# Picking the chosen expert's 64 columns by predicated copies in place of weighted products and a tree of sums

## What was changed

The down-projection weights are laid out so that expert e stands in slot -e mod 8, whose three bits are then the low bits of the rank value that the argmax already computes. ScalarE copies the four low slots (256 columns) of each tile from PSUM to SBUF, and VectorE overwrites them with the four high slots where the top bit is set. Two more predicated copies, over all eight tiles at once, halve 256 columns to 128 and 128 to 64. GpSimd then adds the bias, multiplies by the probability and adds the residual, each on 128x512. The bias is picked by a 0/1 matrix, in one matmul with its high and low parts stacked. ScalarE copies the bias out of PSUM. The weights are loaded by 16 transfers in place of 2. The diff is cut to its core; renamed setup tiles, semaphores and the setup of the bias weights are left out.

```diff
-        down_b_hi = sb("down_b_hi", [P, GT * D], fp32r)
-        down_b_lo = sb("down_b_lo", [P, GT * D], fp32r)
+        down_b_parts = sb("down_b_parts", [P, GT * D], fp32r)
...
+        first = sb("first", [P, GT], int32)
+        slot_bits = sb("slot_bits", [P, GT, 3], int32)
+        bit_values = sb("bit_values", [P, 3], int32)
+        chosen = sb("chosen", [P, 2, GT, EXPERTS])
...
-        picked = sb("picked", [P, GT, EXPERTS * D])
+        setup = sb("setup", [P, GT, EXPERTS * D])
...
+        survivors = setup[:, :, 0:EXPERTS // 2 * D]
+        bias_tok = setup[:, :, 4 * D:5 * D]
+        biased = setup[:, :, 5 * D:6 * D]
+        weighted = setup[:, :, 6 * D:7 * D]
...
+        def slot(e):
+            return -e % EXPERTS
...
# SyncE: one load per expert
-                ffn_loads += [(down_raw[:, c, :].rearrange("p (e d) -> p e d", e=EXPERTS), wd_v[c])]
+                for e in range(EXPERTS):
+                    ffn_loads += [(down_raw[:, c, slot(e) * D:(slot(e) + 1) * D], wd_v[c][:, e, :])]
...
# GpSimd
-                if ffn:
-                    add_pair(0)
-                    add_pair(1)
                 if runs(i, LAG_CONV):
                     inverse_root(eng, 1, i)
                 if ffn:
-                    add_pair(2)
-                    add_pair(3)
...
                     wait_taken(eng, "down_bias", i)
+                    eng.wait_ge(narrowed, 2 * g + 2)
+                    G.tensor_tensor(biased[:, :, :], survivors[:, :, 0:D], bias_tok[:, :, :], ALU.add)\
+                        .then_inc(picks_taken, 1)
+                    eng.wait_ge(picks_taken, g + 1)
+                    eng.wait_ge(prob_ready, g + 1)
+                    G.tensor_tensor(weighted[:, :, :], biased[:, :, :], over_last(top_prob[:, :], D), ALU.mult)\
+                        .then_inc(weighted_ready, 1)
+                    eng.wait_ge(weighted_ready, g + 1)
...
-                    G.tensor_tensor(result[:, :, :], expert_out[:, :, :], base[:, :, :], ALU.add)\
+                    G.tensor_tensor(result[:, :, :], weighted[:, :, :], tiles_of(h_all, g), ALU.add)\
                         .then_inc(result_ready, 1)
...
# ScalarE
+                def low_slots(*which):
+                    for t in which:
+                        if ffn:
+                            group = i - LAG_FFN
+                            if t == 0 and (not isinstance(group, int) or group > 0):
+                                eng.wait_ge(picks_taken, group)
+                            job = f"expert{t}"
+                            wait_full(eng, job, i)
+                            S.activation(survivors[:, t, :], bank[BANK_OF[job]][:, 0:EXPERTS // 2 * D], ACT.Copy)\
+                                .then_inc(low_copied, 1)
...
-                later_windows(6, 7, 8, 9)
+                later_windows(6, 7)
+                low_slots(0)
+                later_windows(8, 9)
+                low_slots(1)
                 if ffn:
                     wait_full(eng, "weights_ch", i)
-                    S.activation(weight_ch[:, :], bank[3][:, 0:P], ACT.Copy).then_inc(free[3], 1)
+                    S.activation(chosen_ch[:, :], bank[3][:, 0:P], ACT.Copy).then_inc(free[3], 1)
+                low_slots(2)
...
# after the two Tanh of phase_k and phase_q
+                if ffn:
+                    wait_full(eng, "down_bias", i)
+                    if not isinstance(g, int) or g > 0:
+                        eng.wait_ge(picks_taken, g)
+                    S.activation(bias_tok, bank[2][:, :].rearrange("p (t d) -> p t d", t=GT), ACT.Copy)\
+                        .then_inc(free[2], 1)
+                low_slots(3, 4)
...
# Sin twice, warm Gelu
                 if conv and not early(i):
                     copy_out(eng, conv_ch[:, :], "conv", i)
+                low_slots(5)
+                if conv and not early(i):
                     copy_residual()
+                low_slots(6, 7)
+                if conv and not early(i):
                     if not isinstance(i, int) or i > 0:
                         square(1, i)
...
# VectorE
-                wait_full(eng, job, i)
-                V.tensor_tensor(picked[:, t, :].rearrange("p (e d) -> p e d", e=EXPERTS),
-                                bank[BANK_OF[job]][:, :].rearrange("p (e d) -> p e d", e=EXPERTS),
-                                over_last(weight[:, t, :], D), ALU.mult).then_inc(free[BANK_OF[job]], 1)
+                eng.wait_ge(low_copied, GT * g + t + 1)
+                half = EXPERTS // 2 * D
+                eng.sem_inc(pick_begun, 1)
+                V.copy_predicated(survivors[:, t, :], slot_bits[:, t, 0:1].broadcast_to([P, half]),
+                                  bank[BANK_OF[job]][:, half:2 * half]).then_inc(free[BANK_OF[job]], 1)
+
+            def narrow(eng, i):
+                g = i - LAG_FFN
+                wait_taken(eng, "expert7", i)
+                for n in range(2):
+                    width = EXPERTS // 4 * D >> n
+                    if n:
+                        eng.wait_ge(narrowed, 2 * g + 1)
+                    eng.sem_inc(pick_begun, 1)
+                    V.copy_predicated(survivors[:, :, 0:width],
+                                      slot_bits[:, :, n + 1:n + 2].broadcast_to([P, GT, width]),
+                                      survivors[:, :, width:2 * width]).then_inc(narrowed, 1)
...
+                    V.tensor_tensor(slot_bits[:, :, :], over_last(first[:, :], 3),
+                                    bit_values[:, :].unsqueeze(1).broadcast_to([P, GT, 3]),
+                                    ALU.bitwise_and).then_inc(bits_ready, 1)
+                    V.tensor_tensor(chosen[:, :, :, :],
+                                    ranked[:, :, :].unsqueeze(1).broadcast_to([P, 2, GT, EXPERTS]),
+                                    over_last(first[:, :], EXPERTS).unsqueeze(1).broadcast_to([P, 2, GT, EXPERTS]),
+                                    ALU.is_equal).then_inc(chosen_ready, 1)
...
-                    V.tensor_tensor(weight[:, :, :], chosen[:, :, :], over_last(top_prob[:, :], EXPERTS),
-                                    ALU.mult).then_inc(weight_ready, 1)
-                    eng.wait_ge(weight_ready, g + 1)
-                    chain(V.tensor_copy(weight_parts[:, 0, :, :].bitcast(fp32r), weight[:, :, :]))
-                    V.tensor_tensor(weight_parts[:, 1, :, :], weight[:, :, :], weight_parts[:, 0, :, :],
-                                    ALU.subtract).then_inc(weight_split, 1)
...
-                    V.tensor_tensor(base[:, :, :], tiles_of(h_all, g),
-                                    bank[2][:, :].rearrange("p (t d) -> p t d", t=GT), ALU.add)\
-                        .then_inc(free[2], 1)
...
                 picks(7)
+                if ffn:
+                    narrow(eng, i)
...
# TensorE
-                    T.matmul(bank[2][:, :], weight_ch[:, :], down_b_hi[:, :], start=True, stop=False)
-                    T.matmul(bank[2][:, :], weight_ch[:, :], down_b_lo[:, :], start=False, stop=True)\
+                    T.matmul(bank[2][:, :], chosen_ch[:, :], down_b_parts[:, :], start=True, stop=True)\
                         .then_inc(full[2], 1)
```

More of the change, by code:

```diff
@@ L188, in build @@
         ranked = sb("ranked", [P, GT, EXPERTS])
-        first = sb("first", [P, GT])
-        chosen = sb("chosen", [P, GT, EXPERTS])
+        first = sb("first", [P, GT], int32)
+        slot_bits = sb("slot_bits", [P, GT, 3], int32)
+        bit_values = sb("bit_values", [P, 3], int32)
+        chosen = sb("chosen", [P, 2, GT, EXPERTS])
         exps = sb("exps", [P, GT, EXPERTS])
@@ L193, in build @@
         top_prob = sb("top_prob", [P, GT])
-        weight = sb("weight", [P, GT, EXPERTS])
-        weight_parts = sb("weight_parts", [P, 2, GT, EXPERTS])
-        weight_ch = sb("weight_ch", [P, P], fp32r)
-        picked = sb("picked", [P, GT, EXPERTS * D])
[L199 to L202, removed]
-            .rearrange("p (k o) -> p k o", k=KSIZE)
[L204 to L212, removed]
+        chosen_ch = sb("chosen_ch", [P, P], fp32r)
+        setup = sb("setup", [P, GT, EXPERTS * D])
+        down_raw = setup[:, 0:2, :]
+        down_b_raw = setup[:, 2, :]
+        norm = setup[:, 3, 0:3 * P]
+        conv_rows = setup[0:D, 4:6, :].rearrange("p t c -> p (t c)")[:, 0:KSIZE * D]\
+            .rearrange("p (k o) -> p k o", k=KSIZE)
+        edge_diff = setup[0:D, 6, 0:KSIZE * 2 * EDGE].rearrange("p (k e) -> p k e", k=KSIZE)
+        x_start_f = setup[:, 6, 2 * P:2 * P + TILES]
+        kq_raw = setup[:, 7, 0:P]
+        up_raw = setup[:, 7, P:P + HIDDEN]
+        x_float = setup[:, 7, P + HIDDEN:2 * P + HIDDEN]
+        survivors = setup[:, :, 0:EXPERTS // 2 * D]
+        bias_tok = setup[:, :, 4 * D:5 * D]
+        biased = setup[:, :, 5 * D:6 * D]
+        weighted = setup[:, :, 6 * D:7 * D]
         result = sb("result", [P, GT, D])
@@ L231, in build @@
         s_query_zero = sem("s_query_zero")
+        s_bit_values = sem("s_bit_values")
```

(69 more changed lines are left out.)

## What the kernel has to compute

```python
# h: 16,384 tokens (64 x 256) x 64 channels, float32
def _L0_ffn_ref(x, W1, b1, Wg, bg, Wd, bd):
    xf = x.reshape(-1, orig_shape[-1])
    H = jax.nn.gelu(xf @ W1 + b1, approximate=False)          # 64 -> 256
    probs = jax.nn.softmax((H @ Wg + bg) / TEMP, axis=-1)     # 8 experts
    assign = jnp.argmax(probs, axis=-1)
    out = jnp.zeros_like(xf)
    for e in range(Wd.shape[0]):
        y = H @ Wd[e] + bd[e]
        sel = (assign == e)[:, None]
        out = out + jnp.where(sel, probs[:, e:e + 1] * y, 0.0)
    return out.reshape(orig_shape)
h = _L0_tok_ref(x, L0_tok_emb, L0_tok_W, L0_tok_b)      # 9 embedding rows gathered per token, then a 576 -> 64 product
h = h + _L0_attn_ref(_layernorm(h), ...)                # phase-feature attention over 256 positions, cumulative sums
h = h + _L0_ffn_ref(_layernorm(h), ...)
```

## Baseline

| | |
|---|---|
| median of three executions | 665.21 us |
| profiled execution: span | 661.4 us |
| PE busy | 577.5 us (87%) |
| DVE busy | 561.0 us (85%) |
| POOL busy | 442.8 us (67%) |
| ACT busy | 360.0 us (54%) |

### One profiled run, no edit

How to read it: one execution, slowest core, us unless ns; L and a number is a source line. 1 busy time by engine, 2 the same in 40 slices (tenths; PEclk the granted TensorE clock), 3 DMA queues, 4 the chain that set the end, 5 groups by cost and what they waited for, 6 DMA issues and landing times.

```text
span 661.4 us, 10684 instructions
## 1 busy us (share of the span) xinstructions
PE 577.5 (87%) x3268; PEld 395.7 (60%) x3268; DVE 561.0 (85%) x1064; ACT 360.0 (54%) x595; POOL 442.8 (67%) x436
## 2 busy tenths in 40 slices
PE   3777799998999999898999999899999989887865
PEld 2445375756757575666757475676657566555544
DVE  3266789999999999999899999999998999997872
ACT  1545684755646475664647475564647566454230
POOL 6464536769586876859587776958687680917356
PEclk9999999999999999999999999999999999998898
DMA  5741313040323214031322304032231400000000
GB/s 153 207 144 29 116 43 103 17 113 30 87 72 85 74 25 134 0 104 54 87 71 58 100 16 118 25 87 71 71 88 32 127 3 14 1 16 1 16 17 16
DMA packets 32889, 43.42 MB, mean 66 GB/s; under 512 B 24423, under 2 KB 24679, under 8 KB 32871
## 3 DMA queue, kind: packets, MB, share of 16 engines
q0 software_dynamic: 10240, 37.76, 19.9%
q1 hardware_dynamic: 22630, 5.43, 3.5%
HBM read 38.98 MB, written 4.19 MB: 65 GB/s over the span
## 4 chain that ended last, share of the span: by engine, by line
POOL 31%; PE 25%; issue 20%; DVE 19%; ACT 3%; DMA 2%; POOLq 1%; DVEq 0%
POOL window L419 15%; PE bank L1002 5%; POOL add L446 4%; POOL add L448 4%; DVE scaled L736 4%; POOL rstd L435 3%; PE bank L1050 3%; PE bank L972 3%; PE bank L948 3%; PE bank L982 2%; DVE normed L739 2%; POOL key_lo L461 2%; DVE normed L738 2%; PE bank L1091 2%; DVE query_lo L713 2%
## 5 line engine op out<-in xcount | busy, mean ns | idle before, releaser
L419 POOL DMA_INDIRECT window<-in_emb,start x128 | 140.7, 1100 | 41.7 <-issue 39.7
L1002 PE MATMUL bank<-down_hi,act_hi 128*128 128x512 f32 x256 | 108.7, 425 | 22.8 <-DVE picked L751 22.2
L435 POOL TENSOR_TENSOR rstd<-variance,minus_half 128x8 f32<-128x8 f32 x32 | 53.9, 1686 | 96.7 <-DVE variance L730 96.7
L501 ACT ACTIVATE window_t<-bank 128x512 f32<-128x512 f32 (+1 forms) x156 | 87.4, 594 | 33.5 <-PE bank L972 33.4
L1002 PE MATMUL bank<-down_hi,act_lo 128*128 128x512 f32 x256 | 101.9, 398 | 0.0
L1002 PE MATMUL bank<-down_lo,act_hi 128*128 128x512 f32 x256 | 101.7, 397 | 0.0
L972 PE MATMUL bank<-ident,window 128*128 128x128 f32 (+1 forms) x640 | 93.3, 279 | 6.7 <-DMA window<-in_emb,start 3.7
L751 DVE TENSOR_TENSOR picked<-bank,weight 128x512 f32<-128x512 f32 x128 | 86.7, 688 | 12.5 <-PE bank L1002 7.8
L446 POOL TENSOR_TENSOR add<-picked 128x512 f32<-128x512 f32 x64 | 88.4, 1381 | 7.9 <-DVE picked L751 7.9
L972 PEld LDWEIGHTS bank<-ident,window 128*128 128x128 f32 (+1 forms) x640 | 75.8, 144 | 21.7 <-DMA window<-in_emb,start 4.4
L1002 PEld LDWEIGHTS bank<-down_hi,act_hi 128*128 128x128 f32 x256 | 48.5, 190 | 53.0 <-issue 38.4
(11 more groups left out here) (148 smaller groups left out, 1165.7 us busy)
## 6 DMA issues: line engine op xcount, KB each, us to landing
out_h<-result SPq DMA_DIRECT2D x16, 256.0 KB
window<-in_emb,start POOLq DMA_INDIRECT x128, 3.9
picked<-in_wd SPq DMA_DIRECT2D x2, 256.0 KB
picked<-in_bd SPq DMA_DIRECT2D x16, 2.0 KB
picked<-in_conv_w SPq DMA_DIRECT2D x1, 144.0 KB
conv_wt<-in_conv_w SPq DMA_DIRECT2D x1, 128.0 KB
picked<-in_w SPq DMA_DIRECT2D x2, 64.0 KB
x_rows<-in_x SPq DMA_DIRECT2D x1, 64.0 KB, 1.9
```

What stands on the lines that cost most here:

```text
L419: eng.indirect_dma_start(out=window[:, t, 0:WINDOW], out_offset=None, in_=emb, in_offset=bass.IndirectOffsetOnAxis(ap=start8[:, t:t + 1], ...
L435: G.tensor_tensor(rstd[s][:, :], variance[s][:, :], minus_half[:, :], ALU.pow)\
L501: S.activation(window_t[0:rows, k, half * HALF:(half + 1) * HALF], bank[BANK_OF[job]][0:rows, :], ACT.Copy).then_inc(free[BANK_OF[job]], 1)
L1002: last = T.matmul(bank[b][:, :], a[:, k, cols], w[:, k, :], start=(k == 0 and n == 0), stop=(k == 1 and n == 2))
```

## Measured

The kernel now needs 6.3% more time.

The changed kernel took 707.17 us, the median of four executions (706.17 to 707.63), against 664.8 us for the kernel before (663.7 to 665.94, now also four executions): a ratio of 1.0635, 95% interval 1.0616 to 1.0655. It is slower by 42 us. The profiled execution's span is 704.4 us, where it was 661.4 us.

A forecast was written before the change was run, and what follows sets the result against it. PE and VectorE, neither full, were taken to hold each other up, with some 2.5 us an iteration to be had. Taking 0.6 us an iteration (8 over thirteen), plus 2 from draining, less 1.5 for the last tile, gave 656 us, 642 to 672.

The forecast's parts named there:

- The largest step that failed: PE in the steady loop: the forecast listed waits and work and gave no term to a change of PE's clock.
- The second step that failed: From the end of expert 7 to the transposes: 8.9 us against about 7, with the normalisation's 1.79 us staying.
- The sum: Whole kernel: 0.6 us off an iteration, 8 over thirteen, 2 from the draining end, less 1.5 for the last tile.
- That VectorE and PE hold each other up: Loop of 37.7 us: PE busy for 35.0, VectorE for 34.8, neither full; at most some 2.5 us to be had.
- the wait of 1.45 us before expert 7: PE's wait until VectorE has taken tile 5; it should vanish, as query_lo's two instructions get shorter.
- The subtraction query_lo: On VectorE, beside two pairs of sums that go: the 4.61 us of its two instructions fall to about 2.5.
- The rates: On VectorE: a pick falls from 0.69 to about 0.42 us; the two narrowing copies take about 1.9 us.
- The fear that predicated copies would take twice that: VectorE's picks and narrowing copies: part of the strongest way to the other side, predicated copies taking twice the assumed rate.
- The strongest way to a slower kernel: Slow predicated copies, or a bank waiting for ScalarE's table loads and fixed order: 1 us more an iteration, 675 us; slower 0.25.
- The idea itself: The whole change in the loop: a gain of 0.6 us an iteration; faster had a chance of 0.62.

The follow-up runs named there:

- a kernel whose wait was 2.8 us: The changed kernel with its two narrowing copies cut to 2 columns of each tile; 670.6 us, ratio 1.008 to the kernel before.
- the kernel before with more work for VectorE: The kernel before plus three predicated copies of 512 columns on VectorE behind the pick of tile 7; 730.09 us, ratio 1.0971.

## Review

### Why the prediction was wrong

The main cause of the 42 us: the way over VectorE to the next features became longer, so that PE stands still for 3.07 us in one piece where it stood for 1.07, and with that its clock falls from 2.4 to 1.2 GHz for nearly 7 us in nine of the eleven iterations between 104 and 544 us and for about half of that in the other two. The way is longer because the two narrowing copies (2.23 us) now stand in it, and because GpSimd's last three operations of a group, each on 128x512, run beside VectorE's normalisation and stretch it by 2.5 us, where GpSimd's sums stretched it by 1.7 before. With those three operations held back until the normalisation was done, and nothing else changed, the kernel took 646.0 us in place of 707.17; with the narrowing copies cut to two columns a tile it took 670.6 us; and with PE merely kept busy through its wait, 679.79 us.

The forecast was 656 us, in 642 to 672.

- The largest step that failed: no term of the sum held the clock. The page of before shows it at 9 tenths or more all through the loop, with waits of 1.45 us and less, and the forecast let it stay so. In the changed kernel 0.50 was granted in a part of every one of these iterations. With PE's wait filled by matmuls the kernel took 679.79 us, so the clock is 27 of the 42 us: without it the changed kernel is 2.4% slower than before and not 6.4%.
- The second step that failed: the way from the last expert's last matmul to the features' transposes was counted as 8.9 us, and it is 10.2 us (444.88 to 455.06); before it was 7.0. The forecast let GpSimd's three operations keep the normalisation as slow as it was, its multiplication at 1.79 us. Before, the collision cost 1.1 us on the multiplication, 0.4 on the cast and 0.1 on the subtraction (1.79, 0.85 and 0.82 us against 0.68, 0.43 and 0.69 undisturbed), 1.7 us in all. After the change it is nothing on the multiplication, but 0.74 us on a copy of 8 columns, 0.72 on the cast and 1.08 on the subtraction, 2.5 us in all. That is 0.8 of the 1.3 us, and the longer copies are another 0.3.
- The sum does not follow from its own terms. The way behind expert 7 was to grow by 1.9 us (8.9 less 7) and expert 7 to come 1.7 us earlier, which makes an iteration 0.2 us longer; the forecast called that "most of" the gain and took 0.6 us off instead. Over thirteen iterations that alone is about 10 us. Measured at full clock, with PE's wait filled, the way grew by 3.1 us and the rest of the iteration shrank by 2.2 us (from 30.7 to 28.5), so an iteration was 0.9 us longer.
- That VectorE and PE hold each other up, and that PE's waits are what the change can move, was right. That the wait of 1.45 us before expert 7 would vanish was right too. The subtraction query_lo, attention work that stands on VectorE ahead of that wait, fell from 4.61 to 1.40 us, where 2.5 was forecast. But the casts ahead of it rose from 0.86 to 2.44 us, because GpSimd's subtraction key_lo (1.3 us) now meets them instead; together 5.47 became 3.84 us.
- The rates were near. A pick, VectorE's choice between the two halves of a tile, was to take 0.42 us and took 0.45; the two narrowing copies were to take 1.9 us and took 2.2. The fear that predicated copies would take twice that did not come true.
- The strongest way to a slower kernel was given as 675 us, 1 us more an iteration, from slow copies or banks that wait for ScalarE. PE waited for a pick for 0.2 us in 440. What the kernel lost came through VectorE, GpSimd and the clock, 3.1 us an iteration.
- The idea itself was worth more than was forecast. An iteration without the collision is 36.18 us, against 37.75 before: 1.6 us, where 0.6 was taken.

The Trainium skill, page "SBUF — State Buffer", section "Who interferes with whom", says that VectorE and GpSimd share a port pair, that a VectorE instruction with two inputs in SBUF, or a copy or cast in a two-port mode, contends with GpSimd, that the loser waits for a whole instruction, and that one with at most one SBUF input outside those modes does not. The traces agree: the copy, the cast and the subtraction were stretched by 0.7 to 1.1 us, about one GpSimd operation of 1.3 us or part of it, while the masking of the scores, which reads one input from PSUM, took 0.68 us beside GpSimd and 0.67 us without. The copy of 8 columns ended 0.04 us after the GpSimd operation that it met. The multiplication, with both inputs in SBUF, began 0.13 us ahead of a GpSimd operation and took its undisturbed 0.68 us, and it was GpSimd's operation that took 1.45 us, where it took 1.04 us when held back.

### What to carry to other kernels

Moving work off GpSimd does not end its collisions with VectorE: what is left is released by a new event, and if that event stands just ahead of the critical VectorE work, the collision moves there. Look at what each remaining GpSimd operation will run beside, and hold it back with a wait where it has slack. Here one such wait took 61 us off. A wait of PE is to be priced with what the clock does behind it, which here cost 2.2 us an iteration on top of a 3.07 us wait; so look at the granted clock whenever PE's busy time rises while its matmuls do not.

### What the runs showed of the hardware

- A VectorE copy of 8 columns took 0.90 us beside a GpSimd operation on 128x512, and 0.16 us without it. So the smallest instruction paid 0.74 us, more than half of the other engine's operation of 1.27 us.
- PE's clock: with a wait of 3.07 us the granted clock fell at each of eleven waits in the loop. In a kernel whose wait was 2.8 us it fell behind four of eleven that had the same work, and with 1.45 us or less, or with the wait filled by matmuls whose results nobody reads, it stayed at 1.00. Which of the waits at 2.8 us are hit is open. Open too is what shorter waits near the long one contribute: the changed kernel has one of 0.88 us shortly ahead of its 3.07 us, the kernel whose clock fell four times has not, and the kernel before with more work for VectorE, with waits of 1.45 us and about 2.8 us, lost the clock in ten of ten iterations. The Trainium skill, page "TensorE: Matmul & The Clock Gate", section "What's actually happening", says that a monitor sets the clock by how busy the array has been lately; these runs agree, since filler work alone kept it at 2.4 GHz.
- A predicated copy on VectorE ran at about the rate of another two-input operation: 448 ns for 256 columns from PSUM with a broadcast mask, where an addition of that size took 416 ns.
